# Adapter stage: the first product split over two column halves of the array, and half of the normalisation on GpSimd

### What does this kernel compute?

```python
def _L1_cond_ref(hidden_states, language_ids, W1, b1, W2, b2, gamma, beta):
    w1 = W1[language_ids]                     # (8, 256, 64)
    w2 = W2[language_ids]                     # (8, 64, 256)
    h = jnp.einsum('bsh,bha->bsa', hidden_states, w1) + b1[language_ids][:, None, :]
    h = jax.nn.relu(h)
    adapted = jnp.einsum('bsa,bah->bsh', h, w2) + b2[language_ids][:, None, :]
    x = hidden_states + adapted
    mean = jnp.mean(x, axis=-1, keepdims=True)
    var = jnp.mean(jnp.square(x - mean), axis=-1, keepdims=True)
    normed = (x - mean) * jax.lax.rsqrt(var + LN_EPS)
    return normed * gamma[language_ids][:, None, :] + beta[language_ids][:, None, :]
```

### What was edited?

The first product of a batch was two matmuls of 256 tokens into 64 columns of the array. It becomes four matmuls of 128 tokens: the first token tile goes to output partitions 0 to 63 and the second to output partitions 64 to 127, each over the two halves of the contraction. The relu therefore becomes two ScalarE instructions, 64 partitions by 128 elements each, that put the two halves side by side again, and the bias is loaded twice (one more small transfer for each batch, during the expert blocks). For batches 0 to 5 the second of the two tiles is normalised on GpSimd and no longer on ScalarE; GpSimd waits for the shift from VectorE before it. The second transposition waits for both engines. Batches 6 and 7 are normalised on VectorE as before.

```diff
--- before.py
+++ after.py
@@ -888,7 +888,7 @@
         aGam = aRows[:, :, KD * A + D:KD * A + D + KD]
         aBet = aRows[:, :, KD * A + D + KD:per]
         base += NB * per
-        aB1 = adapt[0:A, base:base + NB]
+        aB1 = adapt[0:TB * A, base:base + NB]
         base += NB
         RB = 4
         rr = adapt[:, base:base + RB * TOPK * TB * D].rearrange("p (q r t d) -> p q r t d", q=RB, r=TOPK, t=TB)
@@ -1028,7 +1028,9 @@
                 sp.dma_start(aW1[:, at], cW1[one, :, :].rearrange("l (k p) a -> p l k a", p=P)).then_inc(adapt_in, 16)
                 sp.dma_start(aW2[0:A, at, :], cW2[one, :, :].rearrange("l a d -> a l d")).then_inc(adapt_in, 16)
                 sp.dma_start(aW2[A:A + 1, at, :], cb2[one, :].unsqueeze(0)).then_inc(adapt_in, 16)
-                sp.dma_start(aB1[:, at], cb1T[one, :, :].rearrange("l a o -> (l a) o")).then_inc(adapt_in, 16)
+                for t in range(TB):
+                    sp.dma_start(aB1[t * A:(t + 1) * A, at], cb1T[one, :, :].rearrange("l a o -> (l a) o")
+                                 ).then_inc(adapt_in, 16)
                 sp.dma_start(aGam[:, at, :], cgammaT[one, :, :].rearrange("l p k -> p l k")).then_inc(adapt_in, 16)
                 sp.dma_start(aBet[:, at, :], cbetaT[one, :, :].rearrange("l p k -> p l k")).then_inc(adapt_in, 16)
 
@@ -1042,7 +1044,7 @@
             for b in range(NB):
                 t = slice(b * TB, (b + 1) * TB)
                 sp.dma_start(X[:, t, :], res_dram.rearrange("(n p) d -> p n d", p=P)[:, t]).then_inc(ffn1_in, 16)
-            sp.wait_ge(adapt_in, 6 * 16 * NB)
+            sp.wait_ge(adapt_in, 7 * 16 * NB)
             sp.wait_ge(ffn1_in, FFN1_LOADS)
             for u in range(UNR):
                 sp.wait_ge(moe_stored[u], NI * 16)
@@ -1198,7 +1200,7 @@
             "rows_used", "t2_done", "t2c_done", "m1_done", "relu_done", "m2_done", "pre_done", "pre_link"))
         sum_done, bn2_done, rstd2_done, nmr_done, nrm2_done, t3_done, t3c_done, max_done, cp_link = (sem(n) for n in (
             "sum_done", "bn2_done", "rstd2_done", "nmr_done", "nrm2_done", "t3_done", "t3c_done", "max_done", "cp_link"))
-        nrm2_dve, first_rank = sem("nrm2_dve"), sem("first_rank")
+        nrm2_dve, nrm2_pool, first_rank = sem("nrm2_dve"), sem("nrm2_pool"), sem("first_rank")
 
         pT2, pA, pT3 = pR, pG[1], [pG[0], pL[0]]
 
@@ -1222,6 +1224,11 @@
                 pool.wait_ge(bn2_done, b + 1)
                 lk(nc.gpsimd.tensor_tensor(rstd_all[:, t], mvv[:, t, 1], eps2, ALU.add))
                 nc.gpsimd.tensor_tensor(rstd_all[:, t], rstd_all[:, t], mhalf, ALU.pow).then_inc(rstd2_done, 1)
+                if b < NB - 2:
+                    n = b * TB + 1
+                    pool.wait_ge(nmr_done, b + 1)
+                    nc.gpsimd.tensor_scalar(X3[:, n, :], X3[:, n, :], rstd_all[:, n:n + 1], nmr_all[:, n:n + 1],
+                                            ALU.mult, ALU.add).then_inc(nrm2_pool, 1)
 
         def adapt_act(act):
             for step in range(-1, NB + 3):
@@ -1230,7 +1237,10 @@
                     act.wait_ge(m1_done, b + 1)
                     if b:
                         act.wait_ge(m2_done, b)
-                    nc.scalar.activation(aH[0:A, :], pA[0:A, 0:S], ACT.Relu, bias=aB1[:, b:b + 1]).then_inc(relu_done, 1)
+                    for t in range(TB):
+                        last = nc.scalar.activation(aH[0:A, t * P:(t + 1) * P], pA[t * A:(t + 1) * A, 0:P], ACT.Relu,
+                                                    bias=aB1[t * A:(t + 1) * A, b:b + 1])
+                    last.then_inc(relu_done, 1)
                 b = step + 1
                 if b < NB:
                     act.wait_ge(t2_done, b + 1)
@@ -1240,10 +1250,9 @@
                 b = step - 2
                 if 0 <= b < NB - 2:
                     act.wait_ge(nmr_done, b + 1)
-                    for n in range(b * TB, (b + 1) * TB):
-                        last = nc.scalar.activation(X3[:, n, :], X3[:, n, :], ACT.Identity,
-                                                    bias=nmr_all[:, n:n + 1], scale=rstd_all[:, n:n + 1])
-                    last.then_inc(nrm2_done, 1)
+                    n = b * TB
+                    nc.scalar.activation(X3[:, n, :], X3[:, n, :], ACT.Identity, bias=nmr_all[:, n:n + 1],
+                                         scale=rstd_all[:, n:n + 1]).then_inc(nrm2_done, 1)
                 b = step - 3
                 if 0 <= b < NB:
                     act.wait_ge(t3_done, b + 1)
@@ -1307,8 +1316,9 @@
                     if b:
                         pe.wait_ge(relu_done, b)
                     for k in range(KD):
-                        last = nc.tensor.matmul(pA[0:A, 0:S], aW1[:, b, k, :], x2T[:, k, :],
-                                                start=(k == 0), stop=(k == KD - 1))
+                        for t in range(TB):
+                            last = nc.tensor.matmul(pA[t * A:(t + 1) * A, 0:P], aW1[:, b, k, :],
+                                                    x2T[:, k, t * P:(t + 1) * P], start=(k == 0), stop=(k == KD - 1))
                     last.then_inc(m1_done, 1)
                 b = step + 1
                 if b < NB:
@@ -1324,6 +1334,7 @@
                 if 0 <= b < NB:
                     if b < NB - 2:
                         pe.wait_ge(nrm2_done, b + 1)
+                        pe.wait_ge(nrm2_pool, b + 1)
                     else:
                         pe.wait_ge(nrm2_dve, b - NB + 3)
                     if b >= 2:
```

### Where does the old version spend its time?

The page is one execution under the profiler, slowest core; times in us unless marked ns, Lnnn a source line. Parts: engine busy times, 40 slices in busy tenths (PEclk is TensorE's granted clock), DMA queues, the critical chain, the costliest instruction groups (busy, mean ns, idle before and its releaser), DMA issues. The chain is left out here.

```text
span 640.9 us, 13043 instructions
## 1 busy us (share of the span) xinstructions
PE 584.5 (91%) x4267; PEld 427.3 (67%) x4270; DVE 429.2 (67%) x747; ACT 282.1 (44%) x409; POOL 165.6 (26%) x252
## 2 busy tenths in 40 slices
PE   6888999999999999999798799899999999796885
PEld 2676887878888787878447366566666666363344
DVE  2867696968869696977658244344444666398894
ACT  2755464545545453555210133233333334286943
POOL 1000030111212030121310355355555554471001
PEclk9999999999999999999887999999999999997969
DMA  8655235362544445353110234711111111620003
GB/s 259 237 184 208 98 134 182 108 209 64 198 142 171 140 164 165 111 179 117 33 34 0 58 78 140 253 57 57 57 57 57 57 58 42 205 67 0 1 1 131
DMA packets 51133, 72.33 MB, mean 113 GB/s; under 512 B 9061, under 2 KB 41189, under 8 KB 51110
## 3 DMA queue, kind: packets, MB, share of 16 engines
q1 hardware_dynamic: 47366, 61.79, 29.9%
q0 software_dynamic: 3744, 10.23, 5.0%
HBM read 60.60 MB, written 11.40 MB: 112 GB/s over the span
## 5 line engine op out<-in xcount | busy, mean ns | idle before, releaser
L586 PE MATMUL psum_half<-xt_area,ffn_area 128*128 (+1 forms) x512 | 140.5, 274 | 5.3 <-DVE ffn_area L445 3.6
L588 PE MATMUL psum_half<-xt_area,ffn_area 128*128 (+1 forms) x512 | 140.4, 274 | 0.0
L587 PE MATMUL psum_half<-xt_area,ffn_area 128*128 (+1 forms) x512 | 140.3, 274 | 0.0
L541 DVE SCALAR_TENSOR_TENSOR ffn_area<-stage,ffn_area 128x1024 f16<-128x1024 f32 x48 | 64.5, 1358 | 31.7 <-ACT ffn_area L424 31.7
L607 PE MATMUL psum_half<-ffn_area,hid_hl 128*128 128x256 f16 x256 | 70.5, 275 | 10.6 <-DVE E_out L451 7.5
L411 ACT ACTIVATE gelu_g<-psum_half 128x512 f32<-128x512 f32 x64 | 38.1, 595 | 85.4 <-PE psum_half L588 85.4
L609 PE MATMUL psum_half<-ffn_area,hid_hl 128*128 128x256 f16 x256 | 70.4, 275 | 0.0
L610 PE MATMUL psum_half<-ffn_area,hid_hl 128*128 128x256 f16 x256 | 70.4, 275 | 0.0
L424 ACT ACTIVATE ffn_area<-stage 128x1024 f16<-128x1024 f32 x48 | 49.5, 1050 | 30.0 <-DMA stage<-in_Wo 26.6
L1070 DVE SCALAR_TENSOR_TENSOR hid<-psum_half,xb_sb,gelu_g 128x512 f32<-128x512 f32 x39 | 29.3, 751 | 47.9 <-PE psum_half L1131 47.7
L519 DVE SCALAR_TENSOR_TENSOR hid<-psum_half,gelu_g 128x512 f32<-128x512 f32 x64 | 44.1, 689 | 24.7 <-ACT gelu_g L411 22.5
(11 more groups left out here) (226 smaller groups left out, 1135.9 us busy)
## 6 DMA issues: line engine op xcount, KB each, us to landing
stage<-in_Wi SPq DMA_DIRECT2D x16, 1024.0 KB, 5.0
stage<-in_guT SPq DMA_DIRECT2D x8, 1024.0 KB, 4.9
stage<-in_Wo SPq DMA_DIRECT2D x8, 1024.0 KB, 5.9
stage<-in_dnT SPq DMA_DIRECT2D x8, 512.0 KB, 3.5
ffn_area<-moe_rows SPq DMA_DIRECT2D x16, 256.0 KB, 3.7
moe_area<-in_xT SPq DMA_DIRECT2D x8, 256.0 KB, 4.9
moe_area<-in_sWi SPq DMA_DIRECT2D x4, 512.0 KB, 8.0
xb_sb<-in_x SPq DMA_DIRECT2D x8, 256.0 KB, 2.7
```

The costliest lines, as they stand in the source:

```text
L541: nc.vector.scalar_tensor_tensor(flat3(lo), src, scale, flat3(hi), ALU.mult, ALU.subtract).then_inc(conv_lo, 1)
L586: nc.tensor.matmul(o, wh[:, k, f], XTh[:, k, tok], start=(k == 0), stop=False)
L587: nc.tensor.matmul(o, wh[:, k, f], XTl[:, k, tok], start=False, stop=False)
L588: last = nc.tensor.matmul(o, wl[:, k, f], XTh[:, k, tok], start=False, stop=(k == KD - 1))
```

### What were the times without the change?

| what | value |
| --- | --- |
| time, median of 3 runs | 644.84 us (641.84 to 647.77) |
| time of the profiled execution | 642.63 us |
| its span in the profile | 640.9 us |
| TensorE busy, share of the span | 584.5 us, 91% |
| VectorE busy, share of the span | 429.2 us, 67% |
| ScalarE busy, share of the span | 282.1 us, 44% |
| GpSimd busy, share of the span | 165.6 us, 26% |
| adapter stage, first to last work of it | about 554 to 585 us of the span |
| ScalarE in the adapter, one instruction: copy L1239, relu L1233, normalisation of a tile L1244 | 0.59, 0.47, 0.59 us |
| VectorE in the adapter, one instruction: residual sum L1268, shift L1288 | 0.69, 0.14 to 0.60 us |

### What did the forecast say?

TensorE and VectorE were taken as both full, at about 2.9 us a step; a later last sum, partly closed up behind it, made about +1 us at the stage's end: 645.7 us, range 642.4 to 649.0.

### Faster or slower?

Change in run time: +1.1%.

The changed kernel took 649.42 us in the median of 4 runs (648.1 to 653.5), against 643.34 us for the kernel before beside it (4 runs, 640.46 to 647.77): 6.1 us more, ratio 1.0108 with a 95% interval of 1.0056 to 1.0159. Its profiled run took 648.1 us, with a span of 646.0 us against 640.9. The mean granted clock of TensorE was 0.959, 0.956, 0.951 and 0.956 in its runs. The kernel before had a median of 0.968, 0.969 and 0.968 in the three sets of 25, 25 and 13 runs that were taken beside the experiments.

What follows compares the result with a forecast made beforehand.

Steps and rivals of the forecast that it cites:

- GpSimd's loop: GpSimd's work per batch in the adapter: sum, power, tile and wait for the shift, together 3.3 us against a 2.9 us step.
- a round trip to VectorE for the shift: Term of GpSimd's time per batch in the adapter: its wait on VectorE for the shift, put at 0.2 to 0.3 us.
- the last sum: GpSimd's last sum in the adapter, over batches 4 to 7: to reach VectorE near 575.5 us instead of 572.48.
- the way from the last residual addition to the second product of the last batch: End of the adapter, batch 7: 5.1 us, mostly queueing, could close up to 3.3 with a shorter product and emptier TensorE.
- that product: Second product of batch 7, at the adapter's end: expected near 578.8 us instead of 577.57.
- the saving of 0.4 to 0.5 us: First product in the adapter: TensorE credited 0.4 to 0.5 us a step, about 0.6 instead of 1.08 if the halves overlap.
- The tile on GpSimd: Normalising a batch's second tile on GpSimd in the adapter: estimated at about 0.66 us, half the sum's elements at its rate.
- little of the saving could be collected: Adapter: neither saving, on TensorE or ScalarE, shortens VectorE's work, so little can be collected once its maxima run.
- The second relu: ScalarE in the adapter: gains a second relu of about 0.15 us a step while losing one normalisation of 0.59.

### Why was the prediction wrong?

The forecast was 645.7 us, 1 us more than the 644.84 us then known of the kernel before, in a range of 642.4 to 649.0, with 0.93 on no change beyond 1%. Measured were 649.42 us, 6.1 us more than the 643.34 us beside it, ratio 1.0108 (1.0056 to 1.0159). The direction and one of the two causes were right, the size was not. Below, "the shift" is VectorE's small instruction (mean times reciprocal deviation) that the normalisation of a batch waits for, and lengths of the adapter run from its first transposition to its last maximum, in one trace each.

**The main cause.** The adapter grew from 31.6 to 38.2 us. The change laid a ring between GpSimd and VectorE that takes 4.28 us a step, and beneath it, nearly as slow, a TensorE at half clock. In the trace of the changed kernel the first shift comes 0.76 us later than before, and the next four each 4.28 to 4.31 us after the one before, 17.15 us instead of 11.24: together 6.67 us, the whole of the lengthening. Each cause is enough by itself to bring the adapter to about 38 us. With the GpSimd tile alone the shifts still came 4.3 us apart, the adapter took 38.0 us, and the kernel 646.57 us against 643.13. With the split product alone TensorE was full at half clock for 12.5 us, the first shift came 2.2 us later than before and the next two steps took 3.97 and 4.13 us; with 1.1 us more behind the fifth shift, the adapter took 37.6 us, and the kernel 648.13 us against 643.13. Together they cost 6.1 us and not 8.4, as is to be expected where a step waits for the slower of the two.

**The ring was seen, and mis-sized.** The prediction gave GpSimd's loop 3.3 us: the sum, the power, the tile, and a round trip to VectorE for the shift of 0.2 to 0.3 us. That last term is the step that failed: from the end of the power to the tile GpSimd stood idle for 1.21 us. The next shift stands in VectorE's program behind the residual addition, the second addition and the statistics of a whole step, and the residual addition itself waits for the sum that GpSimd makes behind the tile. From the residual addition, which starts as that sum ends, to the next shift the trace shows 2.22 us. The power (0.20 and 1.05 us) runs beside this and is not what closes the loop. So a round is 0.25 from shift to tile, 0.52 to the sum, 1.29 to the residual addition and 2.22 to the next shift, 4.28 us and not 3.3. Three such rounds and the later first shift brought the last sum to VectorE 25.7 us after the start of the stage instead of 19.0: 6.7 us late, not 3.

The order alone makes the ring. With the first product whole, the tile behind GpSimd's sum instead of in front of it shortened the adapter from 38.0 to 33.5 us, and the kernel took 643.75 us against 641.89 (0.3% over the kernel before instead of 0.5%, a difference that the noise of the times hides and only the traces show). The same move in the changed kernel gave 646.27 us, 3.1 over before, while the half clock remained.

**The end did not close up.** The prediction also let the way from the last residual addition to the second product of the last batch shrink from 5.1 to 3.3 us, because TensorE would be emptier. It took 4.6 us. The relu of that batch stands on ScalarE behind the normalisation of a tile, which waited for the shift of the ring's last round (579.33 us), so this way was bound by the ring too. The sum then closes: 1.2 us late were forecast for that product, three rounds at 1.0 us more each make 2.9, the first shift 0.8, the way that did not shrink 1.3, and what follows it 0.4. That is 6.6 us, the growth of the adapter.

**The clock was not in the sum.** The prediction reckoned all of TensorE's work at full clock and took a shorter product for a gain. The clock fell to 0.50 from 555 to 568.5 us, where the kernel before had 1.00 in its trace. There VectorE waited 1.7 us for the second product of batch 1, which is why the first shift was late. At half clock the split product takes 1.06 us from its start to that of the next operation, which is what the whole one took at full clock (1.01), and TensorE's other operations take about twice their time.

That the short product of the early batches brings the low clock is shown over many runs. The median clock was 0.956 to 0.958 in the three kernels that had the split in every batch and no more work on TensorE, and 0.968 to 0.970 with the whole product. With the first three batches whole and the rest split it was 0.974, and the kernel took 643.34 us against 642.12. With half of the contraction left out of the whole product it was also 0.958, and a trace of it has the half clock in the same place, so less work without the split form goes with it too. What in the shorter product does it stays open. The split product issued twice brought the clock back only in part (0.965), and two products on constants behind the first product did not keep it (0.943 to 0.967). The split also brings a second relu that TensorE waits for, which no kernel had alone. Nor do the busy times ahead of the fall tell the kernels apart: in the first 3.58 us of the adapter TensorE was busy for 1.93 us after the change and for only 1.83 us in the kernel before, which kept its clock. The kernels differ in how often a run loses the clock: with half of the contraction left out one trace kept it and another did not, and with the GpSimd tile alone, the product whole, the trace has 3.3 us of half clock in this place. The mean clocks fit roughly: 0.956 against 0.968 is 0.012 x 649 / 0.5, or 15.6 us more at half clock, where the trace has 13.5 in the adapter.

The Trainium skill, on the page "TensorE: Matmul & The Clock Gate", section "HAM oscillation — how this bites in real kernels", tells of a kernel whose bursts of work are shorter than the waits for data between them, and whose clock falls again in each wait. The trace agrees only in that the clock fell behind a stretch with waits, 1.93 us busy of 3.58. The waits of the kernel before were as long there (up to 1.06 us, against 0.96) and its clock stayed, so the page's case does not tell the two apart.

**What was right.** The split product took 0.59 us from start to start at full clock instead of 1.01, so the saving of 0.4 to 0.5 us was right: the two halves do overlap. The Trainium skill says the same on the page "TensorE: Matmul & The Clock Gate", section "Part 3: Packing small matmuls — row/col tiling": products in different column groups run at the same time. The tile on GpSimd took 0.56 us where 0.66 was estimated. That little of the saving could be collected was right too: with half of the product left out and the clock undisturbed, the adapter took 31.0 us instead of 31.6.

**A smaller miss.** The second relu was put at 0.15 us. The two took 0.74 us together against 0.47 for the one, so 0.27 more. With the split on the later batches only and no GpSimd tile, this made ScalarE the limit at full clock (4.88 of 5.00 us), with the shifts 3.28 us apart instead of 2.9. The change's own relief of ScalarE was therefore needed, and no kernel here had the split product, the relief and a full clock with the ring cut.

**What does not add up fully.** The traces with the tile alone and with the tile behind the sum in the changed kernel have adapters 6.4 and 5.5 us longer than before, but their medians rose by 3.4 and 3.1 us. The trace before shows the stage with no half clock at its start, while single runs of that kernel had mean clocks down to 0.953; part of its runs perhaps lose time there already. That was not traced.

### What carries over to other kernels?

Before work is moved to another engine, write down both engines' orders and look for a closed path: what releases the moved operation, what stands behind it, and what on the first engine waits for that before it comes to the next release. The length of that path is the new step, and if it is longer than the old one, the share of busy time tells nothing; put the moved operation behind whatever the other engine waits for. Where TensorE is the full engine and works between waits at the start of a stage, treat a shorter product there as a risk to its clock, and compare the granted clock over several runs and in that stretch before the time. Do not count on added products to hold it: here they did not.

### What did the runs show of the hardware that was not expected?

- Taking about 0.4 us of work a batch from TensorE at the start of the adapter went with a lower clock: the median of the mean clocks was 0.968 with the whole product, 0.958 with the split one or with half of it left out, and 0.974 with three whole batches ahead of the split. The same program (half of the product left out) kept its clock there in one traced run and lost it in another. Once fallen, the clock stayed at 0.50 for some 13 us although TensorE was busy for 13.50 of 13.50 us.
- A VectorE instruction on 2 elements in each partition took 1.11 us instead of 0.14 when GpSimd's sum ran beside it, and ended at 565.45 us with the end of that sum at 565.43. The Trainium skill, on the page "SBUF — State Buffer", section "Who interferes with whom", says that a VectorE instruction with two inputs in SBUF contends with a GpSimd instruction that reads SBUF, over ports that only one of them can hold at a time; the shift has two such inputs, and the trace agrees. It was so the other way round as well: GpSimd's tile took 1.03 us instead of 0.56 where VectorE's residual addition (0.69 us) had started 0.09 us before it.
- Two relus of 64 partitions by 128 elements took 0.74 us where one of 64 by 256 took 0.47, so halving the elements in each partition took a ScalarE instruction from 0.47 to only 0.36 us.
